# A four-layer graph network on one core: last share, last additions and row fetches cut anew at the seam between two loops

## The edit

The shares become six, and the last one has tiles 0 to 4 where it had 0 to 9. The last four groups of columns are added 5, 4, 3 and 3 steps behind their maxima where all had 6. The fetched rows are counted in groups that begin at pairs 0, 1, 3, 7 and 14 where each group had five pairs. The prefetch of one-hots for the next layer waits for pair 12. The lists of row numbers are loaded in two transfers, the later tiles first, and only GpSimd's groups behind the first fourteen, and VectorE, wait for both. Two conditions that are rarely true are put inside one condition that is their sum.

```diff
-SHARES = [(40, 50), (30, 40), (20, 30), (10, 20), (0, 10)]
+SHARES = [(40, 50), (30, 40), (20, 30), (12, 20), (5, 12), (0, 5)]
+
+LEFT_STARTS = [0, 1, 3, 7, 14, HALF]
...
+        def joined_at(g, span):
+
+            return group_at(g, span) + (SUM_LAG if g < NG - 4 else max(SUM_LAG // 2, NG + 1 - g))
...
                 wait(sp, m_ld[-1], l * 32 + 32)
+                wait(sp, "u_ps", l * HALF + HALF // 2)
                 for g in range(STREAM):
                     fetch(l, NCH - 1, GROUPS - STREAM + g, g)
...
-            nc.gpsimd.dma_start(lists[:, :], pos_d.rearrange("(p t) f -> p (t f)", t=RT)).then_inc(S["pos_ld"], 16)
+            in_ranks = pos_d.rearrange("(p t) f -> p (t f)", t=RT)
+            nc.gpsimd.dma_start(lists[:, HALF * PAY:RT * PAY], in_ranks[:, HALF * PAY:RT * PAY]).then_inc(S["pos_ld"], 16)
+            nc.gpsimd.dma_start(lists[:, 0:HALF * PAY], in_ranks[:, 0:HALF * PAY]).then_inc(S["pos_rest"], 16)
             pool.wait_ge(S["pos_ld"], 16)
...
+                    if g == len(LEAD):
+                        pool.wait_ge(S["pos_rest"], 16)
...
-                with pool.If(rest > 0):
...
-                with pool.If(more > 0):
...
+                with pool.If(either > 0):
+                    with pool.If(rest > 0):
...
+                    with pool.If(more > 0):
...
                         nc.gpsimd.indirect_dma_start(Lv[:, a, j, :], None, left,
-                                                     bass.IndirectOffsetOnAxis(ap=rank_i[:, i:i + 1], axis=0)).then_inc(l_ld[j // 5], 16)
+                                                     bass.IndirectOffsetOnAxis(ap=rank_i[:, i:i + 1], axis=0)).then_inc(l_ld[sum(j >= s for s in LEFT_STARTS) - 1], 16)
...
-                        due.setdefault((k + SUM_LAG) // 2, []).append((g, 1))
+                        due.setdefault(joined_at(g, span) // 2, []).append((g, 1))
...
                                     dve.wait_ge(S["pos_ld"], 16)
+                                    dve.wait_ge(S["pos_rest"], 16)
...
+                            if c == NCH - 1 and i == QUADS - 1:
+                                with dve.If(either > 0):
...
-                            if c * QUADS + i == quad_of(end + SUM_LAG) + 1:
-                                with dve.If(rest > 0):
-                                    columns_past_the_plan()
-                                with dve.If(more > 0):
-                                    further_rounds(l)
...
-                    if j % 5 == 0:
-                        wait(dve, l_ld[j // 5], l * 160 + FOUND + 160)
+                    if j in LEFT_STARTS:
+                        at = LEFT_STARTS.index(j)
+                        of_group = 32 * (LEFT_STARTS[at + 1] - j)
+                        wait(dve, l_ld[at], l * of_group + FOUND + of_group)
```

More of the change, by code:

```diff
@@ L230, in build @@
         extra = sb("extra", [1, 1], I32)
-        turns = sb("turns", [1, 1], I32)
+        turns = sb("turns", [1, 2], I32)
+        either_i = turns[0:1, 1:2]
         bigbuf = sb("bigbuf", [P, 320])
@@ L377, in build @@
             "h0_done h0_ps h0_ev "
-            "codes codes_ps codes_ev hot_done ps1 ps1_used ps2 rank_done sc_pos pos_ld "
+            "codes codes_ps codes_ev hot_done ps1 ps1_used ps2 rank_done sc_pos pos_ld pos_rest "
             "e_ready e_used v_ps v_int v_low v_ev vd_st cmp "
@@ L928, in _ @@
             rest = pool.value_load(turns[0:1, 0:1], min_val=0, max_val=REST)
+            either = pool.value_load(either_i[0:1, 0:1], min_val=0, max_val=REST + E // ROUND)
             pool.wait_ge(S["sc_pos"], 16 * TILES)
-            nc.gpsimd.dma_start(lists[:, :], pos_d.rearrange("(p t) f -> p (t f)", t=RT)).then_inc(S["pos_ld"], 16)
+            in_ranks = pos_d.rearrange("(p t) f -> p (t f)", t=RT)
+            nc.gpsimd.dma_start(lists[:, HALF * PAY:RT * PAY], in_ranks[:, HALF * PAY:RT * PAY]).then_inc(S["pos_ld"], 16)
+            nc.gpsimd.dma_start(lists[:, 0:HALF * PAY], in_ranks[:, 0:HALF * PAY]).then_inc(S["pos_rest"], 16)
             pool.wait_ge(S["pos_ld"], 16)
@@ new lines, in _ @@
+                with pool.If(either > 0):
+                    with pool.If(rest > 0):
+                        with pool.Fori(0, rest) as i:
+                            wait(pool, "idx_ready", l * rest + i + RT + 1)
+                            nc.gpsimd.indirect_dma_start(rows[:, 0, :], None, table,
+                                                         bass.IndirectOffsetOnAxis(ap=idx[:, 0:1], axis=0)).then_inc(S["gathered"], 16)
+                        wait(pool, "added", (l + 1) * rest + RT + 1)
+                        for share in range(len(SHARES)):
+                            write(share, "lf_rest")
+                        wait(pool, "lf_rest", (l + 1) * (16 * len(SHARES)))
+                    with pool.If(more > 0):
+                        with pool.Fori(0, more) as k:
+                            with pool.Fori(0, BIG_TILES) as t:
+                                n = (l * more + k) * BIG_TILES + t
+                                wait(pool, "big_ready", n + 1)
+                                nc.gpsimd.indirect_dma_start(big[0], None, windows,
+                                                             bass.IndirectOffsetOnAxis(ap=big_win, axis=0)).then_inc(S["big_found"], 16)
+                                with pool.Fori(0, ROUND // BIG_GROUP) as q:
+                                    wait(pool, "big_next", n * (ROUND // BIG_GROUP) + q + 1)
+                                    for c in range(BIG_GROUP):
+                                        nc.gpsimd.indirect_dma_start(rows[:, c, :], None, table,
+                                                                     bass.IndirectOffsetOnAxis(ap=big_idx[:, c:c + 1], axis=0)).then_inc(S["big_rows"], 16)
+                                wait(pool, "big_added", (n + 1) * ROUND + 1)
+                                nc.gpsimd.inc_swdge_sem([S["big_found"], S["big_rows"]], [16, 16 * ROUND], mode="sub")
+                                pool.sem_inc(S["big_reset"])
+                        for share in range(len(SHARES)):
+                            write(share, "lf_more")
+                        wait(pool, "lf_more", (l + 1) * (16 * len(SHARES)))
@@ L1329, in _ @@
             nc.vector.tensor_scalar(number_of[0:1, :], tops_f[0:1, :], float(RT), None, ALU.add)
-            nc.vector.tensor_copy(turns[0:1, :], upto_f[0:1, ROUND - 1:ROUND]).then_inc(S["turns_done"], 1)
+            step(nc.vector.tensor_copy(turns[0:1, 0:1], upto_f[0:1, ROUND - 1:ROUND]))
+            nc.vector.scalar_tensor_tensor(either_i[0:1, :], turns[0:1, 0:1], 1.0, extra[0:1, :], ALU.mult, ALU.add).then_inc(S["turns_done"], 1)
             dve.wait_ge(S["turns_done"], 1)
@@ L1334, in _ @@
             rest = dve.value_load(turns[0:1, 0:1], min_val=0, max_val=REST)
+            either = dve.value_load(either_i[0:1, 0:1], min_val=0, max_val=REST + E // ROUND)
             def further_rounds(l):
@@ L1583, in dense @@
                             greatest(n, i)
+                            if c == NCH - 1 and i == QUADS - 1:
+                                with dve.If(either > 0):
+                                    with dve.If(rest > 0):
+                                        columns_past_the_plan()
+                                    with dve.If(more > 0):
+                                        further_rounds(l)
                             if numbers:
```

## What the kernel has to compute

```python
def _pna_layer(h, src, dst, WM, bM, WU, bU, g_t, b_t, Wmix, bmix, g_o, b_o):
    n = h.shape[0]
    msg = jnp.concatenate([h[src], h[dst]], axis=1) @ WM + bM
    deg = jax.ops.segment_sum(jnp.ones(src.shape[0], h.dtype), dst, num_segments=n)
    denom = jnp.maximum(deg, 1.0)[:, None]
    s = jax.ops.segment_sum(msg, dst, num_segments=n)
    mean = s / denom
    mean_sq = jax.ops.segment_sum(msg * msg, dst, num_segments=n) / denom
    var = jax.nn.relu(mean_sq - mean * mean)
    std = jnp.sqrt(var + 1e-30)
    has = (deg > 0)[:, None]
    mx = jnp.where(has, jax.ops.segment_max(msg, dst, num_segments=n), 0.0)
    mn = jnp.where(has, jax.ops.segment_min(msg, dst, num_segments=n), 0.0)
    agg = jnp.concatenate([mean, mx, mn, std, var, s], axis=1)
    ...
    hu = (jnp.concatenate([h, agg, agg * amp, agg * att], axis=1) @ WU + bU) / math.sqrt(n)
    hm = jax.nn.leaky_relu(_batchnorm(hu, g_t, b_t) @ Wmix + bmix, 0.01)
    return jax.nn.relu(_batchnorm(hm + h, g_o, b_o)) + h

h = jnp.maximum(_layernorm(x, axis=-1), 0.0)
for i in range(4):
    h = _pna_layer(h, src, dst, ...)
return x + h
```

## Baseline

| What | Value |
| --- | --- |
| Median time of 3 runs | 3728.47 us |
| Profiled execution, its own time | 3731.13 us |
| Its span | 3729.4 us |
| Busy: PE, DVE, ACT, POOL | 3035.2, 3025.6, 1823.6, 2278.4 us |
| Matmuls of the sums (L1902) | 1721.8 us |
| Matmuls of the products (L1890) | 916.3 us |
| GpSimd's gathers of edges (L952), 1828 of them | 1887.4 us |
| GpSimd's fetches of summed rows (L995), 200 | 196.7 us |
| Mean granted TensorE clock | 0.959 |

### One profiled run, no edit

The page is one execution under the profiler, slowest core; times in us unless marked ns, Lnnn a source line. Parts: engine busy times, 40 slices in busy tenths (PEclk is TensorE's granted clock), DMA queues, the critical chain, the costliest instruction groups (busy, mean ns, idle before and its releaser), DMA issues.

```text
span 3729.4 us, 84280 instructions
## 1 busy us (share of the span) xinstructions
PE 3035.2 (81%) x26848; PEld 1789.6 (48%) x26848; DVE 3025.6 (81%) x5957; ACT 1823.6 (49%) x4172; POOL 2278.4 (61%) x2221
## 2 busy tenths in 40 slices
PE   0045788888887799999978799999977899999976
PEld 0022444444446655555548455555556455555564
DVE  6599788888878798888878788888877888888875
ACT  3302344444444655555545555555545655555544
POOL 6401677777775077777762377777760577777650
PEclk9997899999999999999989899999999999999997
DMA  7001888878885166666671366656660565566640
GB/s 221 18 0 36 284 273 276 273 257 287 278 287 199 40 189 192 193 184 200 211 258 39 105 190 187 188 186 206 210 229 8 166 188 188 184 198 202 229 150 36
DMA packets 237982, 675.74 MB, mean 181 GB/s; under 512 B 83871, under 2 KB 101003, under 8 KB 234827
## 3 DMA queue, kind: packets, MB, share of 16 engines
q1 hardware_dynamic: 126673, 426.42, 34.6%
q0 software_dynamic: 78400, 192.26, 17.5%
q10 hardware_dynamic: 32618, 54.15, 4.2%
HBM read 523.47 MB, written 153.60 MB: 182 GB/s over the span
## 4 chain that ended last, share of the span: by engine, by line
issue 20%; POOL 13%; DVE 12%; PE 10%; DMA 10%; ACT 4%; DVEq 1%; ACTq 0%; POOLq 0%
POOL rows L952 12%; DMA rows<-table,lists 9%; PE bank L1988 4%; DVE scr L1461 2%; DVE accL L1538 2%; DVE scr L1470 2%; PE bank L1973 1%; PE bank L1902 1%; PE bank L1984 1%; ACT bank L656 1%; ACT scr L828 1%; DVE accL L1534 1%; POOL accL L995 1%; DVEq L411 1%; PE bank L1890 1%
## 5 line engine op out<-in xcount | busy, mean ns | idle before, releaser
L952 POOL DMA_INDIRECT rows<-table,lists x1828 | 1887.4, 1033 | 647.8 <-issue 522.2
L1902 PE MATMUL bank<-RE,split 125*64 125x482 bf16 x15600 | 1721.8, 370 | 41.9 <-ACT scr L632 39.4
L1902 PEld LDWEIGHTS bank<-RE,split 125*64 125x64 bf16 x15600 | 889.6, 111 | 776.2 <-ACT scr L632 49.3
L1890 PE MATMUL bank<-RE,split 127*64 127x482 bf16 x7800 | 916.3, 371 | 193.4 <-DVE scr L1470 167.1
L656 ACT ACTIVATE bank<-bank 128x964 f32<-128x964 f32 x624 | 576.2, 923 | 632.2 <-DVE scr L1461 621.0
L675 ACT ACTIVATE split<-rows,masks 128x128 f32<-128x128 f32 x1828 | 598.2, 390 | 551.1 <-DMA rows<-table,lists 295.6
L1890 PEld LDWEIGHTS bank<-RE,split 127*64 127x64 bf16 x7800 | 427.8, 110 | 601.9 <-DVE scr L1470 241.3
L1461 DVE TENSOR_TENSOR scr<-scr,bank 128x964 f32<-128x964 f32 x624 | 693.9, 1112 | 24.9 <-ACT scr L651 12.2
L1470 DVE TENSOR_TENSOR scr<-scr,bank 128x964 f32<-128x964 f32 x624 | 693.6, 1112 | 6.5 <-ACT bank L656 3.6
L1533 DVE TENSOR_TENSOR accL<-accL,rows 128x192 f32<-128x192 f32 (+2 forms) x664 | 226.6, 341 | 326.4 <-DMA rows<-table,lists 319.7
L1538 DVE TENSOR_TENSOR accL<-accL,split 128x384 f32<-128x384 f32 (+2 forms) x664 | 346.1, 521 | 40.7 <-ACT split L675 39.5
(11 more groups left out here) (291 smaller groups left out, 2666.3 us busy)
## 6 DMA issues: line engine op xcount, KB each, us to landing
RE<-ohd SPq DMA_DIRECT2D x395, 602.5 KB
RE<-by_chunk SPq DMA_DIRECT2D x130, 602.5 KB
ohd<-RE SPq DMA_DIRECT2D x130, 602.5 KB
rows<-table,lists POOLq DMA_INDIRECT x1828
left<-accL POOLq DMA_DIRECT2D x20, 1280.0 KB
dense_d<-scr ACTq DMA_DIRECT2D x104, 241.0 KB
split<-dense_d ACTq DMA_DIRECT2D x16, 625.0 KB, 6.4
table<-accL SPq DMA_DIRECT2D x18, 448.0 KB
```

The lines of the kernel that those rows point to most:

```text
L952: nc.gpsimd.indirect_dma_start(ring[:, b * GC + k, :], None, table, bass.IndirectOffsetOnAxis(ap=lists[:, c:c + 1], axis=0)).then_inc(col_ ...
L1890: ins = nc.tensor.matmul(pair_bank(i, k)[half(k), 0:CH], split[0:NP + 2, k, q, 0:D], columns_of(k, NP + 2), start=q == 0, stop=q == 2)
L1902: ins = nc.tensor.matmul(SB[h * D:(h + 1) * D, 0:CH], split[0:NP, k, q, h * D:(h + 1) * D], columns_of(k, NP), start=k == 0 and q == 0, st ...
```

## A guess before measuring

It took VectorE's idle at the seam between chunk and pair loops, with TensorE and ScalarE waiting behind it, to be on the path in every layer. 3728.5 - 37 is 3691.5 us, rounded to 3692, range 3680 to 3705.

## On the chip

Run time went down by 0.97%.

The changed kernel takes 3695.57 us (median of 4 runs, 3687.57 to 3700.52) against 3728.55 us, a ratio of 0.9903 with a 95% interval of 0.9885 to 0.9922. That is faster by 33 us in the medians, inside the range of 3680 to 3705 us and close to the forecast of 3692 us. The profiled execution spans 3698.7 us, against 3729.4 us before.

What follows compares the result with a forecast made beforehand.

Steps and rivals of the forecast that it cites:

- this wait: Between chunk loop and pair loop, VectorE idles for the first fetched rows: 36.8 us over four layers, all of it removable.
- the one deduction that it named: At the end of each chunk loop, additions waiting for their masks would cost perhaps 1 us a layer.
- TensorE's clock: At the seam between the loops, the shortened gap might return as much as the 1 us a layer of mask waits.
- The step that explained the gain: At pair 0, counting two fetches instead of ten drops eight steps, 10.3 us; layer 1's pair 0 could start about 1932.
- the earlier write: Last share's write in layer 1 comes at about 1916.8, 3.5 us sooner; half the bytes cut 1 to 2 us of landing.
- the later prefetch: In the pair loop, it takes traffic off the fetches and has the rest of the loop to land; no size given.
- the landing: At the pair loop's start, the last counted fetch's rows land 3.8 us after its issue.
- The margin for pair 3: In layer 1, pair 3's 14 fetches land by 1941.8 and are wanted at 1943.8; groups of 7 and 14 have similar slack.
- The list halves and the single branch: Row-number lists loaded in two transfers and two conditions merged into one: about 1 us gained together.
- The forecast that additions might wait longer for their masks: Slower case: VectorE held 2 us more in four groups and layers, 32 us; starved pairs return 36.8; about 3760 us; slower 0.02.

## Looking back

### Why the prediction was right, and which of its steps were not

The main cause of the gain is that VectorE no longer stands idle between a layer's chunk loop and its pair loop, where it waited for summed rows to be fetched back. These waits fell from 36.8 to 2.0 us, and the stretch from the end of the chunk loop to pair 24, four layers together, from 467.2 to 433.8 us: 33.4 us, where the time fell by 33 us (3728.55 to 3695.57 us). The forecast named this wait and priced it at its whole 36.8 us; the one deduction that it named, 1 us a layer for additions that wait for masks, it let TensorE's clock return. Its sum of 3692 us came within 4 us. That is in part luck: layer 0's share of the gain, 7.2 us of the stretch, was lost again ahead of its last fold, and in the profiled executions 4.2 us of shorter chunk loops in the other layers made up for over half of it.

The step that explained the gain was too simple. It took the finer count of fetches as what removes the wait, because two fetches land 10.3 us before ten do, and the earlier write and the later prefetch as margin. With the finer count alone the wait moved instead: pair 0 still waited 1.7 to 3.0 us and pair 3 then 4.5 to 6.0 us, 30.7 of 36.8 us stayed, and the time was 3719.07 us (ratio 0.9977). With the count left coarse and all the rest of the change in place, 28.4 us stayed. From the kernel before, the finer count took 1.4 us off the stretch, the later prefetch on top of it 19.0 us, and all the rest 13.0 us. So neither half does it; the whole gain needs rows that come early, a count that lets them through, and a free DMA path for the next ones.

What the forecast had too small was the landing. It gave the second fetch the 3.8 us that is the median of the fetches whose landing the profile shows in the kernel before, where pair 0 counted the tenth. Wherever pair 0 waited for its second fetch, in four kernels, that fetch was 6.1 to 7.3 us old. With the finer count alone the DMA engines were full while it was on its way in layer 1 (a share of 1.0), and at 0.74 while the tenth landed in the kernel before. So the finer count saves 2 to 3 us less at pair 0 than the 10.3 us, and the rows that the forecast had landing at 1927 to 1928 in layer 1 (its own terms, 1921.4 + 1.28 + 3.8, give 1926.5) had 5 us to spare only on paper. In the changed kernel the second fetch was issued at 1925.99 and pair 0 started at 1933.14, 7.15 us later and without a wait for them, so little of the margin can have been left.

The later prefetch was counted as a side benefit and had no term in the sum. Without it the changed kernel waits 14.5 us instead of 2.0 and takes 3704.67 us, because the fetch that pair 3 needs is issued among five loads of 602.5 KB and is 6.8 us old, not 3.6, when pair 3 starts. Adding the prefetch to the finer count took the waits from 30.7 to 14.9 us.

The margin for pair 3, which needs 14 fetches, was mis-sized. The forecast had the last write 3.5 us sooner, 1 to 2 us off its landing for half the bytes, the first fetch at 1921.4 and 2 us to spare at pair 3. In layer 1 the write came 2.1 us sooner (1918.30 for 1920.37), the landing took 5.84 us for 5.58, the first fetch started at 1924.72, and pair 3 waited 0.97 us. The write lost 1.6 us on VectorE: the operation that the last addition follows ran at 1916.21 where it ran at 1914.60, with VectorE busy up to it. Whether the additions that the change moved closer put it back was not tried. With the last share back at ten tiles the landing took 6.4 to 6.6 us in layers 1 to 3, so the bytes hardly set it. What does was not tried; in the changed kernel two dense loads of 750 KB each were issued from 1915.58 on, 2.7 us ahead of the write, and the DMA engines ran at a share of 1.00 from 1918 to 1921.

The list halves and the single branch were given a gain of about 1 us. No gain shows. VectorE, which needs both halves, first used the lists at 451.9 to 452.7 us in the five kernels with halves, and at 448.1 to 449.9 us in the three without; it waited 4.8 us for them in the changed kernel, 2.9 us before. The branch left it idle for 5.61 us at the end of layer 0, so that layer's pair 0 started only 0.6 us earlier than before. With the two old branches at their old place the idle was gone. Whether the place or the form makes it was not separated.

The forecast that additions might wait longer for their masks did not come: VectorE's waits of additions for ScalarE were 39.5 us before and 30.6 us after. That TensorE's clock gives time back does not show either: its mean granted clock in the 40 us around the end of layer 1's chunk loop rose from 0.79 to 0.91, but from pair 0 to pair 24 the four layers took 415.0 us where they had taken 412.3 us.

Four things stay open. The chunk loops, summed over four layers, took 2436 to 2454 us in the profiled executions, and even kernels with the same instructions there differ by 13 us, so a time holds more than the part that was changed: the kernel with the coarse count was 21 us faster than before, of which the stretch to pair 24 shows 9.3 us. In the five kernels that have the sum of the two conditions and the halved lists, layer 0's first fold comes at 443.1 to 445.9 us, in the three without at 441.4 to 442.3 us; why was not tried. In the same five, GpSimd waited 7.1 to 9.5 us ahead of layer 0's first fetch, in the three 5.6 to 6.1 us; its own skipped branch stands just there, but no run put that branch back alone. And no run took the closer additions alone away.

### What to carry to other kernels

When an engine waits for the last of several transfers, counting fewer of them moves the wait to the next counted group unless the whole sequence (first issue, pace, landing) stays ahead of the use; check each group's last transfer against its user, with the landing time that holds while other queues are busy (here 6 to 7 us and not 3.8). A prefetch that has time to spare belongs behind the transfers that something waits for: here its place alone decided 12.5 us of waiting (14.5 against 2.0 us). Put a rarely taken branch over a long body where the engine has slack, and look for idle time without a named releaser right behind it.

### What the runs showed of the hardware that was not expected

A skipped condition over a long body left VectorE idle for 4.65 to 5.61 us, once in each of four kernels, in layer 0 only; with two shorter jumps two steps (quads) of the chunk loop earlier no idle shows. The Trainium skill, "Runtime: NRT & Kernel Launch", section "Instruction fetch mechanics", says that a taken branch whose target is not in the current two-page window makes the engine wait until a DMA has fetched the target page. The traces agree: in each of the four a transfer of 8 KB on the instruction queue starts within the idle, and VectorE goes on 1.9 to 2.1 us behind its start. For which engine it was, the traces don't tell, and such transfers also stand where VectorE shows no such idle, so the cause is likely and not shown.

Halving a write from 1280 to 640 KB did not shorten the time until GpSimd went on: 22.4 us in four layers before, 25.4 us after, and 27.5 us with ten tiles at the new place. Layer 0 alone has 5.55, 7.12 and 8.13 us of that.

A fetch of 128 rows took longer to reach its user where the DMA engines were full. With the finer count alone, pair 0 of layer 1 started 6.1 us behind the issue of the fetch that it waited for, at a DMA share of 1.0; in the kernel before it was 4.0 us, at a share of 0.74. For the fetch that pair 3 waits for it was 6.8 us at a share of 1.0 with the prefetch put back early, and 3.6 us at 0.39 in the changed kernel.
